# A directional convolution on 8 cores: the mix in four column groups, and another order of work for the first images

## The chip, the cores and the metric

The kernel runs on the 8 cores of one Trainium2 chip. Each core computes 16 of the 128 images, all of them on its own. A time is the device time of one execution in microseconds, that of the slowest core. The profile is of one execution, on its slowest core (core 6). Engines are named as in the profile: PE (TensorE, matmuls), PEld (its weight loads), DVE (VectorE), ACT (ScalarE), POOL (GpSimd), SP (SyncE, which here only issues DMAs).

## The reference

The input x is (128, 128, 48, 48) in float32. Per image:

```
xn = group_norm(x)                  # 32 groups of 4 channels, over 48 x 48 pixels, eps 1e-5
yc = depthwise 3x3 of xn[0:32]      # 9 taps
yh, yv, yd1, yd2 = depthwise 5-tap lines of 24 channels each: along a row, a column, two diagonals
out_cen = cen2cen @ yc + par2cen @ (yh + yv) + dia2cen @ (yd1 + yd2)
out_dir[g] = cen2dir @ yc + dir2dir @ y[g]   for the four lines g
out = x + concat(out_cen, out_dirs)
```

So there are a normalisation by mean and variance of each group, a depthwise convolution with few taps, a 128 x 128 mix of channels, and the residual.

## The kernel before, in words

**Tiling.** An image is [128 channels, 2304 pixels]. It is cut into five chunks of rows: four of 480 pixels and one of 384 (the "short chunk"). Chunk t = 5m + c is chunk c of image m, and there are T = 80 of them. Numbers are kept in two float16 parts, high and low: the normalised image, the convolution weights, the convolution's result y and the mix weights.

**One image's way.** SP loads it in two halves into one of XR = 8 slots of `images` (line 272). VectorE takes `bn_stats` of each chunk (`stats_piece`, line 461) and combines them. A small matmul with a table of group means gives the mean (`means`, line 713), VectorE makes the gap and the spread from it, a second one gives the variance (`variances`, line 718), ScalarE takes the root (`deviation`, line 405), VectorE makes scale and bias in six small steps (lines 481 to 503, ending in `norm_ready`). With these, ScalarE writes for each chunk the normalised values in float32 (`normalised_chunk`, line 379) and their float16 high part (`high_part`, line 385), and POOL the low part, which is the difference (`low_part`, line 343). When all five chunks of an image are there, nine DMAs copy `split` to `stacked` (`stack_copy`, line 255), where each channel stands on three partitions (high, high, low): copies 0 and 1 need the high parts, copy 2 the low parts. SP issues part 0 of each copy, POOL parts 1 and 2 of each (`stack_rest`, six DMAs). In the text, POOL's six are the ones that land last.

**Convolution and mix.** `conv(t)` waits for all nine copies of its image (`wait_stacked`). It runs 9 passes over the chunk, each of four matmuls that stand in four groups of 32 columns of the array (line 693). ScalarE takes y's high part from PSUM (`y_hi`, line 400), VectorE its low part (`y_lo`, line 539). `mix(t)` is three matmuls with a 128 x 128 weight (line 704). VectorE adds the residual into `images` (line 546), and SP stores half an image at a time (line 276).

**What sets the order.** Each engine's program is written out by hand, and the loops run over the same step t from 0 to 79. In step t TensorE does conv(t) and mix(t-3), and the small matmuls of a later image. ScalarE does y_hi(t), and then `normalise(i)` for every i from normalised(t) up to normalised(t+1): the chunks of images ahead. VectorE does a residual, the statistics of the chunks from measured(t) up to measured(t+1), pieces of the chain to scale and bias (`chain`, at steps counted from chain_step(m)), and y_lo(t). SP issues copies, stores and loads at the steps that its loop names, in order. An engine that waits holds up everything behind it in its program: y_hi(t) waits for conv(t), and the chunks that ScalarE is to normalise in step t stand behind it.

Before, normalised(t) is 11 chunks ahead of t in the steady part (9 to 10 in the first 14 steps); with it the last chunk of image m is normalised in step 4 for image 2, step 9 for image 3 and step 5m - 7 after that. The lines that set this:

```
return min(T, t + NORM_AHEAD, NORM_FIRST + (t if t > 1 else 0) + max(0, t - 2 * NCH - 2) // 2)   # normalised(t)
for i in range(normalised(t), normalised(t + 1)):                                                # ScalarE, after y_hi(t)
    normalise(i)
```

**The head.** Image 0 is loaded in three pieces, images 0 to 4 are measured and images 0 and 1 normalised before the loops. The low parts of image 0 are made by VectorE (2 chunks) and POOL (3). Twelve matmuls on zeros (`warm_up`, line 725) run on TensorE before there is work for it.

Of the kernel before, what the change touches and what calls it, by code (L numbers as in the profile page):

```python
# [28 lines left out]
P = 128  # L29
# [43 lines left out]
YS = 6  # L73
# [3 lines left out]
NORM_FIRST, NORM_AHEAD = 10, 11  # L77
STATS_AHEAD = 21
LOAD_AHEAD = 27
CHAIN_AHEAD = 17  # L80
LATE_MEANS = (4,)
FIRST = 4

ON_VECTOR = 2

ON_POOL = NCH + 2
EARLY_Y = 3
WARM_UP = 12
HALVES = [(0, 2), (3, NCH - 1)]
# [10 lines left out]
def build(nc, x_in, tables_in, out):  # L100
# [6 lines left out]
    with ctx:  # L107
# [29 lines left out]
        mix_hi32 = sb("mix_hi32", [P, P], F32)  # L137
# [8 lines left out]
        tap_hi32 = sb("tap_hi32", [P, TILES, PASSES], F32)  # L146
# [16 lines left out]
        weights_made = sem("weights_made")  # L163
        mix_made = sem("mix_made")
# [15 lines left out]
        stack_loaded = [sem(f"stack_loaded{s}") for s in range(ER)]  # L180
        rest_loaded = [sem(f"rest_loaded{s}") for s in range(ER)]
# [32 lines left out]
        def wait_stacked(eng, m):  # L214

            for done, n in ((stack_loaded[m % ER], COPIES), (rest_loaded[m % ER], 2 * COPIES)):
                eng.wait_ge(done, 16 * n * (m // ER + 1))

        def normalised(t):

            return min(T, t + NORM_AHEAD, NORM_FIRST + (t if t > 1 else 0) + max(0, t - 2 * NCH - 2) // 2)

        def measured(t):

            return NCH * (FIRST + 1) if t <= NCH else min(T, t + STATS_AHEAD)

        def chain_step(m):

            return NCH * m - CHAIN_AHEAD

        def chain_steps(m):

            return (3, 4, 5) if m in LATE_MEANS else (2, 4, 5)
# [27 lines left out]
        def _(sp):  # L261
# [16 lines left out]
            for k, (first, last) in enumerate(((0, 1), (2, 3), (4, 4))):  # L278
                a, b = ROW0[first] * HW, (ROW0[last] + ROWS[last]) * HW
                sp.dma_start(images[:, 0, a:b], x_d[0, :, a:b]).then_inc(first_loaded[k], 16)  # L280
                if k == 1:
                    sp.dma_start(tables[:, :], tables_in).then_inc(tables_loaded, 16)
            for m in (1, 2, 3):
                for h in range(2):
                    load(m, h)
            for copy in range(COPIES):
                stack_copy(sp, 0, copy, 0, stack_loaded[0])
            load(4, 0)
# [3 lines left out]
            for t in range(T + STORE_LAG):  # L292
# [11 lines left out]
                for m in range(FIRST + 1, B):  # L304
# [15 lines left out]
        def _(pool):  # L320
# [12 lines left out]
            def low_part(t):  # L333
# [4 lines left out]
                if t < ON_POOL:  # L338
                    pool.wait_ge(first_xn_made, t + 1 - ON_VECTOR)
                elif t < NORM_FIRST:  # L340
                    pool.wait_ge(second_xn_made, t + 1 - ON_POOL)
# [13 lines left out]
            for t in range(ON_VECTOR, NCH):  # L355
                first_normalise(t)
            for t in range(ON_VECTOR, NCH):
                low_part(t)
            stack_rest(0)
# [8 lines left out]
        def _(act):  # L368
# [39 lines left out]

            act.wait_ge(gaps_zeroed, 1)
# [17 lines left out]
            for t in range(ON_POOL, NORM_FIRST):  # L427

                if t == NORM_FIRST - 2:
                    deviation(FIRST - 2)  # L430
                normalised_chunk(t).then_inc(second_xn_made, 1)
            act.wait_ge(y_scale_made, 1)
            for t in range(T):
# [5 lines left out]
                if t == 2:  # L439
                    deviation(FIRST - 1)  # L440
# [4 lines left out]
        def _(dve):  # L445
# [8 lines left out]
            def stats_piece(m, c):  # L454
                s = m % XR
                if m == 0:
                    if c % 2 == 0:
                        dve.wait_ge(first_loaded[c // 2], 16)
# [68 lines left out]
            def first_low_part(t):  # L527
                dve.wait_ge(dve_xn_made, t + 1)
# [38 lines left out]
            def part_taps():  # L567
# [4 lines left out]
                link(nc.vector.tensor_tensor(tap_hi32[:], tap_hi16[:], tap_hi16[:], ALU.max))  # L572
                link(nc.vector.tensor_tensor(tap_lo32[:], tap_scaled[:], tap_hi32[:], ALU.subtract))
                hi, lo = tables[:, T_PART:T_PART + 1], tables[:, T_PART + 1:T_PART + 2]
                link(nc.vector.tensor_tensor(tap_part[:], tap_hi32[:], spread_over(hi), ALU.mult))
# [16 lines left out]
            def part_mix():  # L592
                w = mix_rows
                link(nc.vector.tensor_scalar(w, w, mix_inv[:, 0:1], None, ALU.mult))
                link(nc.vector.tensor_copy(mix_w16[:, 0, :], w))
                link(nc.vector.tensor_copy(mix_hi32[:], mix_w16[:, 0, :]))
                nc.vector.tensor_tensor(mix_w16[:, 1, :], w, mix_hi32[:], ALU.subtract).then_inc(mix_made, 1)
# [21 lines left out]
            stats_piece(1, 1)  # L619
            first_normalise(1)  # L620
            stats_piece(1, 2)
            first_low_part(1)
            stats_piece(1, 3)
            stats_piece(1, 4)
            channel_stats(1)
# [4 lines left out]
            for c in range(2):  # L630
                stats_piece(2, c)
            scale_and_bias(1)
            for c in range(2, NCH):
                stats_piece(2, c)
            channel_stats(2)
            mix_scales()
            part_mix()
            channel_gap(2)
            channel_spread(2)
            for c in range(2):  # L640
                stats_piece(3, c)
            scale_and_bias(2)
# [179 lines left out]
```

## Time and profile before

| | |
|---|---|
| median of 3 runs | 261.37 us (260.6 to 261.45) |
| the profiled execution | 261.26 us, its slowest core's span 259.5 us |
| spans of the 8 cores | 253.8 to 259.5 us |
| busy on the slowest core | PE 223.3, DVE 177.5, ACT 160.9, POOL 144.3 us |
| DMA | 67.90 MB per core, mean 262 GB/s |
| chain of waits, by engine | PE 80%, DMA 6%, DVE 6%, issue 3%, POOL 2%, ACT 2% |

A span runs from a core's first to its last instruction; the execution's time has 1.8 us around the slowest span. The chain of waits is followed back from the last instruction to what released each one; "issue" in it is time in which the engine waited for nothing that the profile shows, which here can be DMAs that were issued long before. Busy shares are means over a head, a steady part and a tail, with different limits.

### The profile page before, as it was taken

The page shows a single profiled execution, that of the slowest core. Times are in us where ns is not written, and L with a number is a line of the kernel's source. Part 1 is how long each engine was busy: PE and PEld are TensorE (multiplying, and loading weights), DVE is VectorE, ACT ScalarE, POOL GpSimd, SP SyncE. Part 2 cuts the span into 40 slices and gives each one's busy share as a digit, 9 for nine tenths or more (in the row PEclk, how much of TensorE's full clock was granted, in tenths as well). Part 3 has the DMA queues.
Part 4 walks back from the last instruction along what each step waited for, and adds up shares of the span by engine and source line. Part 5 has one row for each costly group of instructions (what it writes and reads, how often), then busy time and mean ns, then how long its engine had stood idle before and what let it go on. Part 6 is the DMA issues. An engine that isn't in the chain of part 4 may idle for free.

```text
span 259.5 us, 7832 instructions; the slowest of 8 cores (253.8 to 259.5 us)
## 1 busy us (share of the span) xinstructions
PE 223.3 (86%) x3196; PEld 112.1 (43%) x3196; DVE 177.5 (68%) x414; ACT 160.9 (62%) x252; POOL 144.3 (56%) x185
## 2 busy tenths in 40 slices
PE   0261096489999999999999999999999999999994
PEld 0221053135555454545454555545454544444441
DVE  2799449927867786868686868777778464545454
ACT  8052435726779777778686877777777777722220
POOL 9378529543576866575756575757484848350000
PEclk9996589959999999999999999999999999999999
DMA  6995904997198999797989897979593938485134
GB/s 156 289 323 169 380 3 136 354 324 258 72 308 312 312 390 335 308 326 303 316 339 311 327 318 315 319 319 327 207 332 136 333 138 314 155 313 227 60 124 182
DMA packets 21490, 67.90 MB, mean 262 GB/s; under 512 B 6480, under 2 KB 7376, under 8 KB 21456
## 3 DMA queue, kind: packets, MB, share of 16 engines
q1 hardware_dynamic: 13776, 52.66, 56.3%
q0 software_dynamic: 7680, 14.75, 17.6%
q8 instruction: 25, 0.41, 0.6%
q14 instruction: 9, 0.07, 0.1%
HBM read 19.05 MB, written 18.87 MB: 146 GB/s over the span
## 4 chain that ended last, share of the span: by engine, by line
PE 80%; DMA 6%; DVE 6%; issue 3%; POOL 2%; ACT 2%; SPq 0%; DVEq 0%; POOLq 0%; ACTq 0%
PE y_ps L693 58%; PE out_ps L704 20%; DMA stacked<-split 3%; DMA images<-x 3%; DVE piece_stats L461 1%; ACT split L385 1%; POOL stacked L255 1%; DVE spread L475 1%; PE stat_ps L713 1%; DVE y_sb L539 1%; PE stat_ps L718 1%; DVE images L546 1%; POOL split L343 1%; DVE norm_scale L498 0%; SPq L280 0%
## 5 line engine op out<-in xcount | busy, mean ns | idle before, releaser
L693 PE MATMUL y_ps<-stacked,conv_w 128*32 128x480 f16 (+1 forms) x2880 | 161.6, 367 | 13.3 <-DMA stacked<-split 8.5
L343 POOL TENSOR_TENSOR split<-xn_piece,split 128x480 f16<-128x480 f32 (+1 forms) x75 | 77.6, 1042 | 76.6 <-ACT split L385 68.3
L693 PEld LDWEIGHTS y_ps<-stacked,conv_w 128*32 128x32 f16 x2880 | 80.2, 97 | 78.0 <-issue 36.1
L539 DVE SCALAR_TENSOR_TENSOR y_sb<-y_ps,y_scale,y_sb 128x480 f16<-128x480 f32 (+1 forms) x80 | 55.5, 695 | 62.1 <-ACT y_sb L400 62.1
L400 ACT ACTIVATE y_sb<-y_ps,y_scale 128x480 f16<-128x480 f32 (+1 forms) x80 | 51.4, 643 | 67.3 <-PE y_ps L693 67.2
L385 ACT ACTIVATE split<-images,norm_bias,norm_scale 128x480 f16<-128x480 f32 (+1 forms) x80 | 60.1, 760 | 2.6 <-DVE norm_bias L503 2.6
L704 PE MATMUL out_ps<-y_sb,mix_w 128*128 128x480 f16 (+1 forms) x240 | 60.9, 364 | 0.0
L379 ACT ACTIVATE xn_piece<-images,norm_bias,norm_scale 128x480 f32<-128x480 f32 (+1 forms) x73 | 55.4, 760 | 0.0
L255 POOL DMA_DIRECT2D stacked<-split x96 | 52.2, 546 | 2.5 <-PE y_ps L693 0.4
L461 DVE BATCH_NORM_STATS2 piece_stats<-images 128x6 f32<-128x480 f32 (+1 forms) x80 | 49.4, 628 | 4.6 <-DMA images<-x 4.6
L546 DVE SCALAR_TENSOR_TENSOR images<-out_ps,images 128x480 f32<-128x480 f32 (+1 forms) x80 | 50.0, 628 | 0.0
L704 PEld LDWEIGHTS out_ps<-y_sb,mix_w 128*128 128x128 f16 x240 | 17.3, 98 | 38.9 <-issue 19.3
L713 PE MATMUL stat_ps<-chan_stats,tables 128*128 128x1 f32 x32 | 5.4, 238 | 15.0 <-DVE chan_stats L465 15.0
L405 ACT ACTIVATE std<-stat_ps,eps 128x1 f32<-128x1 f32 x16 | 4.0, 249 | 22.1 <-PE stat_ps L718 22.1
L713 PEld LDWEIGHTS stat_ps<-chan_stats,tables 128*128 128x128 f32 x32 | 6.4, 214 | 18.3 <-issue 11.2
L718 PEld LDWEIGHTS stat_ps<-spread,tables 128*128 128x128 f32 x32 | 6.2, 205 | 6.1 <-DVE spread L475 4.7
L718 PE MATMUL stat_ps<-spread,tables 128*128 128x1 f32 x32 | 5.3, 234 | 3.9 <-DVE spread L475 3.9
L324 POOL MEMSET stacked<- 128x5212 uint32 (+1 forms) x2 | 7.7, 3898 | 0.3 <-POOLq L812 0.3
L470 DVE TENSOR_TENSOR mean_gap<-chan_stats,stat_ps 128x1 f32<-128x1 f32 x16 | 2.4, 147 | 6.6 <-PE stat_ps L713 6.5
L475 DVE SCALAR_TENSOR_TENSOR spread<-mean_gap,chan_stats 128x1 f32<-128x1 f32 x16 | 6.2, 388 | 0.1
L329 POOL TENSOR_SCALAR images<-images,norm_scale,norm_bias 128x480 f32<-128x480 f32 (+1 forms) x3 | 2.6, 890 | 5.8 <-DVE norm_bias L503 5.8
L725 PE MATMUL out_ps<-stacked 128*96 128x480 f16 x12 | 5.0, 608 | 0.0
(41 smaller groups left out, 47.8 us busy)
## 6 DMA issues: line engine op xcount, KB each, us to landing
stacked<-split SPq DMA_DIRECT2D x48, 299.8 KB, 3.7
stacked<-split POOLq DMA_DIRECT2D x96, 149.9 KB, 5.1
images<-x SPq DMA_DIRECT2D x15, 720.0 KB, 9.3
out<-images SPq DMA_DIRECT2D x15, 720.0 KB, 7.3
images<-x SPq DMA_DIRECT2D x15, 432.0 KB, 7.8
out<-images SPq DMA_DIRECT2D x15, 432.0 KB, 4.4
images<-x SPq DMA_DIRECT2D x2, 480.0 KB, 5.8
out<-images SPq DMA_DIRECT2D x4, 240.0 KB, 2.1
```

The lines of the kernel that those rows point to most:

```text
L255: eng.dma_start(stacked[SLOTS * a + copy:SLOTS * (b - 1) + copy + 1:SLOTS, e, :, BASE:BASE + SPAN], split[SLOTS * a:SLOTS * b, n, copy // ...
L343: nc.gpsimd.tensor_tensor(rows(split[:, m % NR, 1, :], at, ROWS[c]), xn(t).rearrange("p (r w) -> p r w", w=HW), rows(split[:, m % NR, 0, : ...
L379: return nc.scalar.activation(xn(t), pixels(images[:, m % XR, :], c), ACT.Identity, bias=norm_bias[:, m % 4:m % 4 + 1], scale=norm_scale[: ...
L385: nc.scalar.activation(rows(split[:, m % NR, 0, :], ROW0[c] * PITCH, ROWS[c]), px.rearrange("p (r w) -> p r w", w=HW), ACT.Identity, bias= ...
L400: nc.scalar.activation(y_sb[:, t % YS, 0, 0:n], y_ps[:, t % YR, 0:n], ACT.Identity, scale=y_scale[:, 0:1]).then_inc(y_hi_made, 1)
L461: nc.vector.bn_stats(piece_stats[:, m % 2, c, :], pixels(images[:, s, :], c)).then_inc(stats_made, 1)
L539: nc.vector.scalar_tensor_tensor(y_sb[:, t % YS, 1, 0:n], y_ps[:, t % YR, 0:n], y_scale[:, 0:1], y_sb[:, t % YS, 0, 0:n], ALU.mult, ALU.su ...
L546: nc.vector.scalar_tensor_tensor(px, out_ps[:, t % OR, 0:ROWS[c] * HW], 1.0 / Y_SCALE, px, ALU.mult, ALU.add).then_inc(added, 1)
L693: mm = nc.tensor.matmul(y_ps[WIDE * j:WIDE * (j + 1), t % YR, 0:ROWS[c] * HW], conv_w16[:, j, k, :], rows(stacked[:, m % ER, j, :], BASE + ...
L704: mm = nc.tensor.matmul(out_ps[:, t % OR, 0:n], mix_w16[:, w, :], y_sb[:, t % YS, y, 0:n], start=(k == 0), stop=(k == 2))
L713: nc.tensor.matmul(stat_ps[:, 2 * (m % 2):2 * (m % 2) + 1], group_mean, chan_stats[:, m % 2, 0:1], start=True, stop=True).then_inc(group_m ...
L718: nc.tensor.matmul(stat_ps[:, 2 * (m % 2) + 1:2 * (m % 2) + 2], group_mean, spread[:, :], start=True, stop=True).then_inc(group_var_made, 1)
```

## The change

It has two parts.

**Mix in column groups.** Each of the three matmuls of a mix becomes four, one for each group of 32 output channels, in the same column groups as the convolution. The matmuls for means and variances stay as they are.

**The order of the first images.** Tables are loaded through ScalarE's queue. Image 0's load pieces are chunks 0, 1 to 2 and 3 to 4. VectorE measures only image 0 before it normalises, then makes low parts 0 to 2, the weight tables and the mix scales, and only then measures image 1; images 2 to 5 are measured and get their statistics in the first steps of the loop. ScalarE makes chunk 4's float32 values, issues the six rest copies of image 0 in POOL's place, and scales the mix table. Its y_hi(0) to y_hi(2) stand among the chunks of image 1. The chunks ahead come from a list, NORMALISED, and after it are 9 or 10 ahead: the last chunk of an image is normalised in step 8 for image 2, 11 for image 3, 5m - 5 for images 4 to 6 and 5m - 6 later. Loads of later images come 22 steps ahead instead of 27, statistics 18 instead of 21. Two copies of a float16 table back to float32 go away, as the subtraction now reads float16.

```diff
-NORM_FIRST, NORM_AHEAD = 10, 11
-STATS_AHEAD = 21
-LOAD_AHEAD = 27
-CHAIN_AHEAD = 17
-FIRST = 4
+NORMALISED = [10, 10, 10, 10, 10, 10, 12, 13, 14, 16, 17, 18, 20, 21, 22, 23, 25]
+NORM_AHEAD = 9
+MEASURED = [11, 13, 15, 17, 19, 20, 21, 22, 24, 25, 26, 28, 29]
+STATS_AHEAD = 18
+LOAD_AHEAD = 22
+CHAIN_STEP = {2: 1, 3: 4, 4: 8, 5: 12}
+CHAIN_AHEAD = 14
+FIRST = 2
...
+PIECES = [(0, 0), (1, 2), (3, 4)]
...
         def normalised(t):
-            return min(T, t + NORM_AHEAD, NORM_FIRST + (t if t > 1 else 0) + max(0, t - 2 * NCH - 2) // 2)
+            return NORMALISED[t] if t < len(NORMALISED) else min(T, t + NORM_AHEAD + (1 if t >= 6 * NCH else 0))
...
+            act.dma_start(tables[:, :], tables_in).then_inc(tables_loaded, 16)
...
             for t in range(NCH):
                 high_part(t)
+            normalised_chunk(NCH - 1).then_inc(second_xn_made, 1)
+            for copy in range(2):
+                for part in (1, 2):
+                    stack_copy(act, 0, copy, part, first_rest_loaded)
+            act.wait_ge(y_scale_made, 1)
+            nc.scalar.activation(mix_rows, mix_rows, ACT.Identity, scale=mix_inv[:, 0:1]).then_inc(mix_scaled, 1)
+            act.wait_ge(mix_scaled, 1)
+            nc.scalar.activation(mix_w16[:, 0, :], mix_rows, ACT.Identity).then_inc(mix_scaled, 1)
+            for part in (1, 2):
+                stack_copy(act, 0, 2, part, first_rest_loaded)
             deviation(1)
+            y_hi(0)
             place_free(1)
-            for t in range(NCH, NORM_FIRST):
+            for t in range(NCH, NCH + 3):
                 high_part(t)
+            y_hi(1)
+            for t in range(NCH + 3, 2 * NCH):
+                high_part(t)
+            normalised_chunk(ON_POOL).then_inc(second_xn_made, 1)
+            y_hi(2)
+            for t in range(ON_POOL + 1, 2 * NCH):
                 normalised_chunk(t).then_inc(second_xn_made, 1)
-            for t in range(T):
+            for t in range(EARLY_Y, T):
...
             scale_and_bias(0)
-            stats_piece(1, 0)
             dve.wait_ge(norm_ready, 1)
-            first_normalise(0)
-            first_low_part(0)
...
+            for t in range(2):
+                first_normalise(t)
+                first_low_part(t)
+            first_low_part(2)
             for j in range(TILES):
                 weight_table(j)
+            mix_scales()
+            for c in range(NCH):
+                stats_piece(1, c)
+            channel_stats(1)
+            part_mix()
             channel_gap(1)
             channel_spread(1)
...
                 for k, (w, y) in enumerate(((0, 0), (1, 0), (0, 1))):
-                    mm = nc.tensor.matmul(out_ps[:, t % OR, 0:n], mix_w16[:, w, :], y_sb[:, t % YS, y, 0:n],
-                                          start=(k == 0), stop=(k == 2))
+                    for j in range(TILES):
+                        own = slice(WIDE * j, WIDE * (j + 1))
+                        mm = nc.tensor.matmul(out_ps[own, t % OR, 0:n], mix_w16[:, w, own], y_sb[:, t % YS, y, 0:n],
+                                              start=(k == 0), stop=(k == 2))
```

## Rows read from the trace of the kernel before

**Rows 1.** The page's first line: span and the cores' range

```profile
span 259.5 us, 7832 instructions; the slowest of 8 cores (253.8 to 259.5 us)
```

**Rows 2.** The page's 40 slices of 6.5 us: busy tenths, TensorE's clock in tenths

```profile
PE   0261096489999999999999999999999999999994
...
PEclk9996589959999999999999999999999999999999
```

**Rows 3.** Chain of waits, 47 to 60 and 119 to 136: start us, us, what

```profile
48.24 4.85 issue
53.09 3.79 PE y_ps L693 x36
...
119.59 1.62 PE y_ps L693 x35
...
129.53 0.59 PE out_ps L704 x3
130.13 1.99 PE y_ps L693 x35
132.12 0.71 PE out_ps L704 x3
132.83 1.62 PE y_ps L693 x35
134.45 0.71 PE out_ps L704 x3
135.16 0.12 PE stat_ps L713 x2
```

**Rows 4.** Groups of instructions by line: count, busy us, mean ns, idle before

```profile
L693 PEld LDWEIGHTS y_ps<-stacked,conv_w 128*32 128x32 f16 x2880 | 80.2, 97 | 78.0 <-issue 36.1
...
L461 DVE BATCH_NORM_STATS2 piece_stats<-images 128x6 f32<-128x480 f32 (+1 forms) x80 | 49.4, 628 | 4.6 <-DMA images<-x 4.6
```

**Rows 5.** Timeline, ScalarE 56 to 67 and 129 to 139, POOL 133 to 139

```profile
56.93 0.66 ACT L400 ACTIVATE y_sb<-y_ps,y_scale 128x480 f16<-128x480 f32 x1 [6.43 <-PE y_ps L693]
...
60.58 0.66 ACT L400 ACTIVATE y_sb<-y_ps,y_scale 128x480 f16<-128x480 f32 x1 [1.63 <-PE y_ps L693]
...
65.97 0.66 ACT L400 ACTIVATE y_sb<-y_ps,y_scale 128x480 f16<-128x480 f32 x1 [0.57 <-PE y_ps L693]
...
132.21 0.66 ACT L400 ACTIVATE y_sb<-y_ps,y_scale 128x480 f16<-128x480 f32 x1 [0.57 <-PE y_ps L693]
...
134.14 0.89 POOL L343 TENSOR_TENSOR split<-xn_piece,split 128x384 f16<-128x384 f32 x1 [1.31 <-ACT split L385]
134.97 3.42 POOL L255 DMA_DIRECT2D stacked<-split  x6
```

**Rows 6.** Line 255 on POOL, copies of images 1, 8 and 14: duration, first and last start

```profile
L255 POOL DMA_DIRECT2D stacked<-split x6: 537/537/606, 39.4 to 42.2; - x6
DMA to landing us min/median/max: 2.3/8.4/10.8
...
L255 POOL DMA_DIRECT2D stacked<-split x6: 537/539/575, 135.0 to 137.9; - x6
DMA to landing us min/median/max: 3.3/5.4/6.5
...
L255 POOL DMA_DIRECT2D stacked<-split x6: 538/538/575, 214.5 to 217.3; - x6
DMA to landing us min/median/max: 3.9/4.8/5.2
```

**Rows 7.** Windows of one image: us, busy of five engines, PEclk, DMA share, GB/s

```profile
86.50:99.75 13.25, 13.25 (x207) 6.76 (x199) 10.03 (x25) 9.97 (x16) 9.69 (x14) 1.00 1.00 357
126.30:139.50 13.20, 13.20 (x204) 6.75 (x199) 9.98 (x25) 9.97 (x16) 8.32 (x12) 1.00 0.94 325
```

**Rows 8.** Timeline, ScalarE 14 to 17 and VectorE 24.4 to 26

```profile
14.12 3.42 ACT L385 ACTIVATE split<-images,norm_bias,norm_scale 128x480 f16<-128x480 f32 x5 [1.44 <-DVE norm_bias L503]
...
24.69 0.16 DVE L503 SCALAR_TENSOR_TENSOR norm_bias<-stat_ps,norm_scale 128x1 f32<-128x1 f32 x1
```

More of the change, by code:

```diff
@@ L163, in build @@
         weights_made = sem("weights_made")
+        mix_scaled = sem("mix_scaled")
         mix_made = sem("mix_made")
@@ L214, in wait_stacked @@
         def wait_stacked(eng, m):
-            for done, n in ((stack_loaded[m % ER], COPIES), (rest_loaded[m % ER], 2 * COPIES)):
-                eng.wait_ge(done, 16 * n * (m // ER + 1))
+            eng.wait_ge(stack_loaded[m % ER], 16 * COPIES * (m // ER + 1))
+            eng.wait_ge(first_rest_loaded if m == 0 else rest_loaded[m % ER],
+                        16 * 2 * COPIES * (m // ER + (1 if m % ER or m == 0 else 0)))
         def normalised(t):
-            return min(T, t + NORM_AHEAD, NORM_FIRST + (t if t > 1 else 0) + max(0, t - 2 * NCH - 2) // 2)
+            return NORMALISED[t] if t < len(NORMALISED) else min(T, t + NORM_AHEAD + (1 if t >= 6 * NCH else 0))
         def measured(t):
-            return NCH * (FIRST + 1) if t <= NCH else min(T, t + STATS_AHEAD)
+            return MEASURED[t] if t < len(MEASURED) else min(T, t + STATS_AHEAD)
         def chain_step(m):
-            return NCH * m - CHAIN_AHEAD
+            return CHAIN_STEP[m] if m in CHAIN_STEP else NCH * m - CHAIN_AHEAD
         def chain_steps(m):
-            return (3, 4, 5) if m in LATE_MEANS else (2, 4, 5)
+            return (2, 3, 4) if m < 4 else (1, 2, 3) if m == 4 else (1, 3, 4)
         def normalised_step(m):
@@ L276, in store @@
                 sp.dma_start(half(out_d[m, :, :], h), half(images[:, m % XR, :], h)).then_inc(stored[m % XR][h], 16)
-            for k, (first, last) in enumerate(((0, 1), (2, 3), (4, 4))):
+            for k, (first, last) in enumerate(PIECES):
                 a, b = ROW0[first] * HW, (ROW0[last] + ROWS[last]) * HW
                 sp.dma_start(images[:, 0, a:b], x_d[0, :, a:b]).then_inc(first_loaded[k], 16)
-                if k == 1:
-                    sp.dma_start(tables[:, :], tables_in).then_inc(tables_loaded, 16)
-            for m in (1, 2, 3):
+            for m in (1, 2):
                 for h in range(2):
                     load(m, h)
+            load(3, 0)
             for copy in range(COPIES):
                 stack_copy(sp, 0, copy, 0, stack_loaded[0])
+            load(3, 1)
             load(4, 0)
@@ L303, in _ @@
                             store(m, h)
-                for m in range(FIRST + 1, B):
+                for m in range(LOADED, B):
                     for h in range(2):
@@ L337, in low_part @@
                 pool.wait_ge(hi_made, t + 1)
[L338 to L341, printed above, removed]
+                if t in (2, 3):
+                    pool.wait_ge(first_xn_made, t - 1)
+                elif t == NCH - 1:
+                    pool.wait_ge(second_xn_made, 1)
+                elif t < ON_POOL:
+                    pool.wait_ge(first_xn_made, 3 + t - NCH)
+                elif t < 2 * NCH:
+                    pool.wait_ge(second_xn_made, 2 + t - ON_POOL)
                 at = ROW0[c] * PITCH
@@ L354, in _ @@
                 pool.wait_ge(stack_zeroed[e], ZEROED[e])
-            for t in range(ON_VECTOR, NCH):
+            for t in (2, 3):
                 first_normalise(t)
@@ L456, in stats_piece @@
                 if m == 0:
-                    if c % 2 == 0:
-                        dve.wait_ge(first_loaded[c // 2], 16)
+                    for k, (first, _) in enumerate(PIECES):
+                        if c == first:
+                            dve.wait_ge(first_loaded[k], 16)
                 elif c in (HALVES[0][0], HALVES[1][0]):
@@ L527, in first_low_part @@
             def first_low_part(t):
-                dve.wait_ge(dve_xn_made, t + 1)
+                if t < 2:
+                    dve.wait_ge(dve_xn_made, t + 1)
+                else:
+                    dve.wait_ge(first_xn_made, 1)
                 dve.wait_ge(hi_made, t + 1)
@@ L592, in part_mix @@
             def part_mix():
[L593 to L597, printed above, removed]
+                dve.wait_ge(mix_scaled, 2)
+                nc.vector.tensor_tensor(mix_w16[:, 1, :], mix_rows, mix_w16[:, 0, :], ALU.subtract).then_inc(mix_made, 1)
             for n in range(NR):
```

68 lines of the change are left out of this document (7 added, 61 removed).

## The prediction

> **What bounds the kernel now.** I read the spans first [rows 1]: the slowest core took 259.5 us, the fastest 253.8, with the same work on each, so they differ by stalls. Then the busy tenths of TensorE and its clock in 40 slices [rows 2]: nine in nearly every slice from about 58 us on, holes before that. The chain of waits says the same in order [rows 3]. It has "issue" for 4.85 us from 48.24, then the convolution of chunk 5 (image 1's first) in 3.79 us, and from there on TensorE alone: 1.99 us of convolution and 0.71 us of mix per chunk, chunk after chunk. Two convolutions of an image's short chunk stand at 119.59 and 132.83: 13.24 us per image. The 4.85 us is the wait for the stacked copies of image 1: the last of them was issued at 42.2 and landed 10.8 us later, at 53.0 [rows 6], and the convolution started at 53.09. So two things make the time: TensorE's work per chunk, and the moments at which an image's copies have landed.
>
> The busy shares of the other engines don't bind (10.0 us of 13.2 on VectorE and ScalarE, [rows 7]), but the DMA engines are near full: share 0.94 at 325 GB/s in one image, 1.00 at 357 in another [rows 7].
>
> **Part 1: mix in column groups.** A chunk of 480 columns takes 1.99 + 0.71 = 2.70 us; with the short one's 1.62 and the mix's 0.59 for 384 columns it is 2.21 [rows 3]. Both hold 12 passes (9 of convolution, 3 of mix), so 96 columns in 12 passes cost 0.49 us, a pass of 480 columns 0.204 us (2.4 GHz), and 12 of them 2.45. The other 0.25 us of a chunk is spent around the passes, and I put most of it down to the two turns from column groups to the full array and back. The change makes the mix of column groups too, so both turns go. Gain: between 0 (if the 0.25 belongs to each group of matmuls, whatever its tiling) and 0.25; I take 0.22, for a small part stays with each pass. The matmuls for mean and variance stay on the full array. Each costs 0.12 us now, from the end of a mix at 135.16 to the next convolution [rows 3], behind a mix that is full too; afterwards it has both turns to itself, 0.32. An image then takes 13.25 - 5 x 0.22 + 2 x 0.20 = 12.55 us: 0.7 less, and 1.1 less for the last image, which has no statistics.
>
> The four groups need 12 weight loads per mix where 3 did. Convolution's 36 loads of 97 ns [rows 4] lie beside its 36 matmuls, which together take 1.99 us [rows 3], so I cost the loads at nothing. The Trainium skill's page "TensorE: Matmul & The Clock Gate", section "Part 3: Packing small matmuls — row/col tiling", has a rule against it: a weight load overlaps running matmuls only when its row group differs, and column groups share all their rows. By that rule the 12 loads would stand in line; the trace of the convolution doesn't agree (36 x 97 ns alone is 3.5 us, more than its whole 1.99).
>
> **Part 2: the head up to image 1.** Removed ahead of image 0's normalisation: one cast of 0.2 us and, behind it, a statistics piece of 0.65 us on VectorE. Added: the last piece of the load now holds two chunks, so one more statistics piece (0.6) comes after it. Norm 0 stays where it was, at about 14.1 [rows 8]. ScalarE's five high parts end at 17.5 [rows 8]. Low parts are shared by three engines: POOL has two in place of three, VectorE three, which ends them near 19.4 instead of 20.4. ScalarE issues four of the six rest copies at 18.3 to 20.5 (0.54 us each, as POOL's [rows 6]), then waits for the mix scales (VectorE: 19.4, weight tables 1.5, scales 0.7: 21.6), and issues the last two at 22.4 and 22.9, hardly before POOL's last in the kernel before. But less stands in the queues ahead of them, and most copies are already landed; I take 3.5 to 4 us to landing instead of 8.5. Image 0 could start at 26.5 to 27 instead of 31.9.
>
> That gain doesn't reach image 1. VectorE now measures image 1 (5 x 0.63, [rows 4]) only behind the mix scales: 21.6 + 3.1 + 0.3, then mean, variance, deviation and six small steps: norm 1 at about 28.1, before 24.7 [rows 8]. ScalarE's queue holds y_hi(0) ahead of image 1's high parts, and that waits for convolution 0, which starts at 27 at the low clock and ends near 30.9. Behind it stand 3 y_hi, 5 high parts and 3 float32 copies: 3 x 0.65 + 8 x 0.68 = 7.4, so 38.3, and POOL's last low part (0.9) ends at 39.2 to 39.8. POOL's six copies of image 1 start at 39.5, as now [rows 6]. From POOL's first issue to the last landing took 13.6 us for this image (39.45 to 53.0), with three load pieces of later images issued beside it (SP's queue has them right behind image 1's copies); 9.4 for image 8 (135.0 to 137.9 + 6.5) and about 7.9 for image 14, when loads are over [rows 6]. The change leaves two such pieces beside image 1: I take 10.9, so convolution 5 starts at 50.4, 2.7 us earlier than now (bounds 7.9 and 13.6: 47.4 to 53.1).
>
> **Part 3: how late an image is normalised.** This decides the forecast. In step t of its loop ScalarE does y_hi(t), which waits for convolution t, and then the chunks from normalised(t) up to normalised(t+1). Image m's copies can only be made when its last chunk is through, so they hang on one y_hi. Before, image 2's is y_hi(4), image 3's y_hi(9), every later one's y_hi(5m-7). After, by the list NORMALISED: image 2's is y_hi(8), image 3's y_hi(11), images 4 to 6 y_hi(5m-5), later ones y_hi(5m-6).
>
> From that y_hi to the last landing, for image 8: y_hi at 132.21, its last low part at 134.14, POOL's first copy at 134.97 [rows 5], landed by 144.4 [rows 6]. That is 2.8 + 9.4 = 12.2 us; I use 12.1. Images 3 and 4 have two chunks in that step, which adds two ScalarE passes of 0.75: 13.6. What TensorE has left to do meanwhile: before, seven chunks less one convolution, 16.2 us, so the copies landed 4 us early. After, for images 7 and up, six chunks less one convolution: 0.47 + 12.55 = 13.0 us; just enough. Images 4 to 6: 10.5. Image 3: 0.47 + 3 chunks and two statistics, 8.1. Image 2: 0.47 + one short chunk and its statistics, 3.0. TensorE waits for the rest:
>
> From the first convolution of one image to the next one's, instead of 13.25:
> - Image 1 to 2: the restart is at the low clock, as now (1.2 GHz, [rows 2]); y_hi(8) comes 12.9 us after convolution 5 (53.09 to 65.97, [rows 3, 5]), 12.75 with the cheaper mixes. 12.75 + 12.1 = 24.85. The kernel before had 12.9 + 3.0 = 15.9. Cost 9.0.
> - Image 2 to 3: a wait of 9 us lets the clock fall again. y_hi(11) is the second of its image: 60.58 - 53.09 = 7.5, less 0.2. 7.3 + 13.6 = 20.9. Cost 7.6.
> - Image 3 to 4: the wait was 5 us, low clock again: y_hi(15) after 56.93 - 53.09 = 3.85 [rows 5]. 3.85 + 13.6 = 17.45. Cost 4.2.
> - Images 4 to 5 and 5 to 6: waits near 2 us, full clock: 1.99 + 0.15 + 12.1 = 14.25. Cost 1.0 each.
> - Image 6 to 7: -0.7. Images 8 to 11: -0.4 each, as 13.0 us won't always do with the DMA engines full [rows 7]. Images 12 to 15: -0.7 each. The last: -1.1.
>
> **Sum**, on the profiled execution's own 261.26 us (1.8 outside the span): -2.7 + 9.0 + 7.6 + 4.2 + 2.0 - 0.7 - 1.6 - 2.8 - 1.1 = +13.9, so 275.2. That execution lies 0.1 below the median of the runs, 261.37. Forecast 275.3 us, 5% slower. Edits left at nothing: tables loaded through ScalarE's queue (it only clears room in SP's), the two mix-table passes on ScalarE (ahead of convolution 0's end anyway), loads 22 instead of 27 steps ahead (stores release the slots earlier than either, and the statistics that need them are later too).
>
> **Rivals.**
> Copies land much faster while TensorE waits (faster than before). The place is the landing of POOL's six copies, the price 12.1 us above. With 7.9 instead of 9.4 and 10.9, the sum is -5.7 + 7.3 + 5.8 + 2.6 and then -0.7 per image: +1.2, 262.5, about no change. Only below 7.4 us from first issue to last landing does it turn faster. With 6.3, halfway to the floor of 2.9 for the issues and 2.3 for the shortest landing [rows 6], the waits at images 4 to 6 vanish and the total is -7.0 + 6.0 + 4.5 - 9.5 = -6, 255. For: image 14, with a quieter queue, is already faster than image 8. Against: even that one shows nothing near 6.
> DMA saturation. The 325 GB/s of one image in 13.2 us become 342 in 12.55, between the two rows of [rows 7]. If landings lengthen by 1 to 1.5 us, images 2 to 6 pay 5 to 7 more and images 7 to 11 about 0.7 each: 283. Against: the long waits of the head thin the traffic.
> Column groups give nothing (the 0.25 stays): the 0.7 per image is lost but the copies are less late: 275.2 + 7 = 282.
> Weight loads in line: 12 x 0.097 - 0.2 per chunk, times 80: 77 us more, over 340. The rule on row groups named above would do this.
>
> **How the numbers follow.** A measurement here can tell 0.3% (0.8 us) from no change. Chances: the forecast 0.62 (its own range 270 to 281: 0.9 us more or less on five landings), saturation 0.13, no gain from column groups 0.05, loads in line 0.01; quiet landings around 262.5 have 0.08 (0.03 of it within 0.3%), and faster landings 0.11. So slower 0.86, same 0.03, faster 0.11. The range 263 to 285 leaves out the fast rival and the extreme one.
>
> **What would show it.** Mix in twelve matmuls and about 2.48 us per long chunk; the first convolution near 27 and the sixth near 50; "issue" or copies in the chain just before convolutions 10 (about 9 us), 15 (5), 20, 25 and 30 (2 each), with the clock down after the first two; y_hi(8) followed by image 2's last high part and POOL's copies. It is wrong if convolution 10 starts less than 6 us after convolution 9 has ended, if POOL's six copies land within 7 us of the first issue, or if chunks still take 2.70 us.

## The result and the profile after

The changed kernel takes 301.03 us (median of 4 runs, 298.2 to 302.44) against 261.41 us for the kernel before: a ratio of 1.151, 95% interval 1.142 to 1.160. It is slower, as forecast, but by 39.6 us where 13.9 were forecast, and outside the stated range (263 to 285). The profiled execution took 302.44 us, with a span of 300.6 us on its slowest core, now core 2.

The page answers to [rows 1] and [rows 2] with these lines: the span, busy times, the tenths of TensorE in 40 slices (now 7.5 us each), its clock in tenths, and the DMA engines.

```profile
span 300.6 us, 9269 instructions; the slowest of 8 cores (291.4 to 300.6 us)
...
PE 226.3 (75%) x3916; PEld 150.8 (50%) x3916; DVE 180.2 (60%) x411; ACT 162.3 (54%) x255; POOL 139.2 (46%) x177
...
PE   0521682596297199396894999798989999999994
...
PEclk9985598599589579689796899999999999999999
```

TensorE's busy time has hardly moved (223.3 to 226.3 us), and so have those of the others. What has grown is idle time between, up to the 22nd slice and a little from the 26th to the 30th, and with it the stretches at the low clock (5 and 6 in `PEclk`, up to the 22nd slice).

The chain of waits around images 1 and 2 (start us, us, what) shows both parts of the change in a few lines; it answers to [rows 3].

```profile
49.70 6.63 issue
56.33 3.79 PE y_ps L681 x36
...
61.31 0.31 PE stat_ps L703 x2
61.62 1.99 PE y_ps L681 x35
63.61 0.61 PE out_ps L694 x12
...
72.82 6.10 DMA stacked<-split
78.92 2.06 issue
80.98 1.36 PE y_ps L681 x8
```

A mix (line 694) is twelve matmuls in 0.61 us where it was three in 0.71, and in the steady part the convolution takes 1.87 where it was 1.99. The row of a statistics step takes 0.31 instead of 0.12, and the convolution behind it 1.99 again. The forecast's reason, that the step now turns the array to full and back by itself, fits this; no run shows it by itself. But then the chain leaves TensorE: ScalarE normalises image 2's last chunk at 69.54, the copies land, and convolution 10 starts at 80.98 at the low clock. ScalarE's timeline shows what that chunk stood behind, y_hi(8) at 68.98 (it answers to [rows 5]):

```profile
68.98 0.66 ACT L411 ACTIVATE y_sb<-y_ps,y_scale 128x480 f16<-128x480 f32 x1 [0.35 <-PE y_ps L681]
69.54 0.70 ACT L390 ACTIVATE xn_piece<-images,norm_bias,norm_scale 128x384 f32<-128x384 f32 x1
70.14 0.70 ACT L396 ACTIVATE split<-images,norm_bias,norm_scale 128x384 f16<-128x384 f32 x1
```

The first convolutions of the images on core 2, and the landing of the last copy after POOL's first issue, against the forecast:

| image | first convolution, us | since the one before | forecast | landing | forecast |
|---|---|---|---|---|---|
| 0 | 33.0 | | 26.5 to 27 | | |
| 1 | 56.3 | 23.3 | 23.5 | 11.0 | 10.9 |
| 2 | 81.0 | 24.65 | 24.85 | 9.2 | 9.3 |
| 3 | 104.4 | 23.4 | 20.9 | 12.7 | 9.3 |
| 4 | 125.1 | 20.7 | 17.45 | 12.6 | 9.3 |
| 5 | 143.6 | 18.45 | 14.25 | 11.4 | 9.3 |
| 6 | 162.3 | 18.8 | 14.25 | 12.4 | 9.3 |
| 7 | 177.3 | 15.0 | 12.55 | 10.6 | |
| 8 to 11 | 191.8 to 233.3 | 14.0 each | 12.85 | 12.1 to 13.3 | |
| 12 to 15 | 246.0 to 282.7 | 12.4 each | 12.55 | 8.5 to 9.8 | |

In every image from 1 to 6 and from 8 to 11 on this core the first convolution starts 0.1 us after the last landing. The difference to the forecast (27.2 us for the profiled execution) is 5.9 us up to image 1, all of it from image 0, then 2.5, 3.25, 4.2, 4.5, 2.4 and 4.5 us (images 8 to 11 together). Image 2 came as forecast.

The landings of image 2's and image 4's copies by the lines for POOL's copies (durations, first and last start, time to landing), as in [rows 6]:

```profile
L263 POOL DMA_DIRECT2D stacked<-split x6: 537/538/575, 71.7 to 74.5; - x6
DMA to landing us min/median/max: 3.3/5.4/6.4
...
L263 POOL DMA_DIRECT2D stacked<-split x6: 537/538/575, 112.4 to 115.3; - x6
DMA to landing us min/median/max: 3.8/5.4/9.7
```

And what SP issued beside image 4's copies, from its timeline (284 is a store, 280 a load):

```profile
111.60 1.84 SPq L263 DMA_DIRECT2D stacked<-split  x3
113.49 1.34 SPq L284 DMA_DIRECT2D out<-images  x1
114.88 0.92 SPq L280 DMA_DIRECT2D images<-x  x1
116.70 0.56 SPq L284 DMA_DIRECT2D out<-images  x1
117.31 1.31 SPq L280 DMA_DIRECT2D images<-x  x1
```

In the kernel before the same stretch of image 8, whose landing of 9.4 us I had taken for all, looks like this:

```profile
134.15 1.20 SPq L255 DMA_DIRECT2D stacked<-split  x2
135.40 0.58 SPq L276 DMA_DIRECT2D out<-images  x1
136.08 0.83 SPq L255 DMA_DIRECT2D stacked<-split  x1
136.96 1.63 SPq L272 DMA_DIRECT2D images<-x  x1
139.36 0.61 SPq L276 DMA_DIRECT2D out<-images  x1
140.01 1.66 SPq L272 DMA_DIRECT2D images<-x  x1
```

The two stretches are nearly alike. Counted from POOL's first copy (134.97 before, 112.43 after), a store, a load, a store and a load follow at 0.4, 2.0, 4.4 and 5.0 us before, and at 1.1, 2.5, 4.3 and 4.9 us after. So the times of issue don't tell the 9.4 us of the one from the 12.6 us of the other. The DMA engines were full in both. From POOL's first issue to the last landing, before and after (columns of [rows 7]):

```profile
134.97:144.36 9.39, 9.39 (x145) 4.83 (x148) 6.63 (x15) 7.17 (x13) 6.43 (x10) 1.00 0.97 330
...
112.43:125.02 12.59, 7.77 (x148) 5.09 (x148) 7.71 (x20) 7.18 (x12) 7.52 (x11) 0.90 0.95 322
```

9.39 us at 330 GB/s are 3.1 MB, 12.59 us at 322 are 4.1 MB. The copies' own bytes are the same, so 1 MB more of other transfers went through before the last copy had landed. Image 8 was also only one value of the kernel before: on the same core the landings of its images 2 to 11 took 8.7 to 11.3 us. That was a reading, not yet a proof: the four pieces could be a bystander. The first experiments put it to the test.

### The profile page after: what moved, and what is told of

It reads as the page before. It is cut to its first block, busy times and chain, and to the rows that moved or that the text cites. A ratio compares the mean times of both kernels' runs of the same rounds, so it can differ in the third digit from the quotient of the medians.

```text
span 300.6 us, 9269 instructions; the slowest of 8 cores (291.4 to 300.6 us)
## 1 busy us (share of the span) xinstructions
PE 226.3 (75%) x3916; PEld 150.8 (50%) x3916; DVE 180.2 (60%) x411; ACT 162.3 (54%) x255; POOL 139.2 (46%) x177
## 4 chain that ended last, share of the span: by engine, by line
PE 61%; DMA 14%; issue 11%; ACT 6%; DVE 2%; ACTq 2%; SPq 1%; POOL 0%; DVEq 0%; POOLq 0%
PE y_ps L681 46%; PE out_ps L694 13%; DMA stacked<-split 11%; ACT split L396 3%; DMA images<-x 2%; ACTq L263 2%; ACT xn_piece L390 1%; ACT y_sb L411 1%; PE stat_ps L703 1%; PE stat_ps L708 1%; SPq L263 1%; DVE images L571 1%; POOL split L355 0%; DVE y_sb L564 0%; DVE piece_stats L483 0%
## 5 line engine op out<-in xcount | busy, mean ns | idle before, releaser
L681 PE MATMUL y_ps<-stacked,conv_w 128*32 128x480 f16 (+1 forms) x2880 | 173.1, 382 | 49.1 <-issue 42.1
L681 PEld LDWEIGHTS y_ps<-stacked,conv_w 128*32 128x32 f16 x2880 | 102.1, 100 | 96.0 <-issue 65.2
L694 PE MATMUL out_ps<-y_sb,mix_w 128*32 128x480 f16 (+1 forms) x960 | 67.6, 369 | 0.1
L263 POOL DMA_DIRECT2D stacked<-split x90 | 48.9, 546 | 2.6 <-issue 0.3
L694 PEld LDWEIGHTS out_ps<-y_sb,mix_w 128*32 128x32 f16 x960 | 38.0, 100 | 13.7 <-issue 3.1
L703 PEld LDWEIGHTS stat_ps<-chan_stats,tables 128*128 128x128 f32 x32 | 5.2, 203 | 26.2 <-DVE chan_stats L487 14.1
L520 DVE SCALAR_TENSOR_TENSOR norm_scale<-newton 128x1 f32<-128x1 f32 x16 | 8.0, 501 | 0.1
L708 PE MATMUL stat_ps<-spread,tables 128*128 128x1 f32 x32 | 6.5, 274 | 1.9 <-DVE spread L497 1.9
L337 POOL TENSOR_SCALAR xn_piece<-images,norm_scale,norm_bias 128x480 f32<-128x480 f32 x2 | 1.5, 741 | 8.5 <-DVE norm_bias L525 8.5
L337 POOL TENSOR_SCALAR images<-images,norm_scale,norm_bias 128x480 f32<-128x480 f32 x2 | 2.4, 1180 | 5.6 <-DVE norm_bias L525 5.6
## 6 DMA issues: line engine op xcount, KB each, us to landing
stacked<-split POOLq DMA_DIRECT2D x90, 149.9 KB, 5.7
stacked<-split ACTq DMA_DIRECT2D x6, 149.9 KB
```

The source lines that it names most:

```text
L263: eng.dma_start(stacked[SLOTS * a + copy:SLOTS * (b - 1) + copy + 1:SLOTS, e, :, BASE:BASE + SPAN], split[SLOTS * a:SLOTS * b, n, copy // ...
L681: mm = nc.tensor.matmul(y_ps[WIDE * j:WIDE * (j + 1), t % YR, 0:ROWS[c] * HW], conv_w16[:, j, k, :], rows(stacked[:, m % ER, j, :], BASE + ...
L694: mm = nc.tensor.matmul(out_ps[own, t % OR, 0:n], mix_w16[:, w, own], y_sb[:, t % YS, y, 0:n], start=(k == 0), stop=(k == 2))
L703: nc.tensor.matmul(stat_ps[:, 2 * (m % 2):2 * (m % 2) + 1], group_mean, chan_stats[:, m % 2, 0:1], start=True, stop=True).then_inc(group_m ...
L708: nc.tensor.matmul(stat_ps[:, 2 * (m % 2) + 1:2 * (m % 2) + 2], group_mean, spread[:, :], start=True, stop=True).then_inc(group_var_made, 1)
```

## The experiments

The theory: (1) how late ScalarE normalises an image, set by the list NORMALISED, makes nearly all of the loss; (2) the landing of the copies is longer than before because stores and loads share the DMA engines with them; (3) column groups are a gain by themselves. Rivals: the rest of the new head, or the spread statistics, lose the time; DMA landings are slow by themselves, or the queues limit the rate whatever the order; column groups press the queues and bring nothing.

**Column groups alone** (`e1_mix_only`), on the kernel before:

```diff
-                    mm = nc.tensor.matmul(out_ps[:, t % OR, 0:n], mix_w16[:, w, :], ...
+                    for j in range(TILES):
+                        own = slice(WIDE * j, WIDE * (j + 1))
+                        mm = nc.tensor.matmul(out_ps[own, t % OR, 0:n], mix_w16[:, w, own], ...
```

> The kernel before with the mix in column groups alone. If column groups take off both turns between convolution and mix (0.7 us per image, seen as 2.48 us per long chunk) and the copies still land 2 to 4 us early, as they did by 4 us before: 250 to 252 us. If the shorter images press the DMA queues so that the copies become late by themselves: 256 or more, with waits in front of convolutions 5m. If column groups give nothing: 261.

Measured: 255.33 us, ratio 0.978 (0.975 to 0.981). From its chain of waits in the steady part, a chunk of 1.87 + 0.61 = 2.48 us and a statistics step:

```profile
129.90 1.87 PE y_ps L693 x36
131.78 0.61 PE out_ps L706 x12
...
134.49 0.31 PE stat_ps L715 x2
```

An image takes 12.77 us where 13.25 were, and 11.75 once the statistics are over. Without statistics an image of the kernel before took 13.02 us (its last ones), so the column groups give (13.02 - 11.75) / 5 = 0.25 us per chunk, and each of an image's two statistics steps costs (12.77 - 11.75) / 2 = 0.51 us where it cost (13.25 - 13.02) / 2 = 0.12.

The gain is 6 us and not 9 to 11: 0.5 per image instead of 0.7, and on its slowest core image 3 waits for its copies (its first convolution starts 0.1 us after they have landed). Images 5 to 8 lose 2.0 us more on that core, in short stops of TensorE for which the profile shows no wait. So (3) holds, with a smaller size.

**The new order without column groups** (`e2_order_only`): the changed kernel with the three full matmuls of the mix back.

> The changed kernel with the mix on the full array again. If the landing of the copies sets the time from image 2 to 11, a longer mix only shortens TensorE's waits: about 301 plus 0.7 for images 12 to 15 and 1.1 for the last, 303 to 306. If work and waits add up: 312. If the column groups themselves slowed the changed kernel: under 298.

Measured: 307.38 us, ratio 1.176 (1.171 to 1.181). The column groups are worth some 6 us in the changed kernel too; I had set 303 to 306 for landings that swallow part of it, and 312 for plain addition. The value lies between, so this run doesn't separate the two sharply. It does say that the loss is in the new order, loads and head included: 46 us.

**SP holds its stores and loads** (`e3_hold`), in SP's loop of the changed kernel:

```diff
                     if i == 0:
-                        for copy in range(2):
+                        for copy in range(COPIES):
                             stack_copy(sp, m, copy, 0, stack_loaded[m % ER])
-                    if i == 1:
-                        stack_copy(sp, m, 2, 0, stack_loaded[m % ER])
+                        wait_stacked(sp, m)
```

> The changed kernel, but SP issues its three copies of an image together and then waits until all nine have landed before it goes on to stores and loads. Theory: the copies land late (12 to 13 us after POOL's first issue for images 3 to 11, where 9.4 was expected) because SP issues up to four pieces of stores and loads (2.3 MB) right beside them. Then landings fall to 8 to 9 us, images 3 to 6 come 3 us earlier each, images 7 to 11 run at TensorE's 12.6: about 280. Rival: the landing is slow by itself (POOL's issues, the copies' own bytes, all engines waiting alike): landings stay over 11 and the time is 300 or more, as loads now come late too.

Measured: 288.32 us, 12.7 less than the changed kernel. Image 4's copies on POOL and what SP did after its own three:

```profile
L263 POOL DMA_DIRECT2D stacked<-split x6: 537/537/575, 103.7 to 106.5; - x6
DMA to landing us min/median/max: 5.0/5.3/5.9
```

```profile
102.83 1.83 SPq L263 DMA_DIRECT2D stacked<-split  x3
112.51 0.35 SPq L284 DMA_DIRECT2D out<-images  x1
```

The longest landing of one copy is 5.9 us where it was 9.7, and from the first issue image 4 takes 8.8 us where it took 12.6. On its slowest core images 2 to 6 follow in 22.6, 18.2, 15.2, 14.9 and 14.65 us, instead of 24.65, 23.4, 20.7, 18.45 and 18.8. So (2) holds for these. Part of this gain is the clock's: the waits are shorter, and the first convolutions of images 3 to 6 take 2.1 to 2.2 us, at full clock, instead of 3.4 to 4.1. The other side came too, for later images: held loads are late, and VectorE waits for them (between 150 and 205 us, its own waits):

```profile
DVE piece_stats L482 <- DMA images<-x: 8.1, 7, 2.3
```

Images 7 to 11 took 12.8 to 16.4 us, which is why the run stayed above the 280 expected. Here the hold paid only where the queues had room later.

**Stores without their bytes** (`e4_small_stores`): each store moves 48 columns of its half image, with all its waits, so most of the result is never written.

```diff
-                sp.dma_start(half(out_d[m, :, :], h), half(images[:, m % XR, :], h)).then_inc(stored[m % XR][h], 16)
+                sp.dma_start(half(out_d[m, :, :], h)[:, 0:HW],
+                             half(images[:, m % XR, :], h)[:, 0:HW]).then_inc(stored[m % XR][h], 16)
```

> The changed kernel, but each store writes only the first of its rows of pixels (48 of 1440 or 864), so nearly all of the 18.9 MB written per core is left out; all waits and issues stay. Theory of traffic: landings of images 3 to 11 fall by the stores' share of what stands beside the copies (1152 of about 4100 KB, so from 12.5 to 9 or 10 us), 285 to 290. Rival that the landing is slow by itself: 299 to 302.

Measured: 286.13 us, 14.9 less. Nothing but bytes was taken away. POOL's six copies of image 4:

```profile
L263 POOL DMA_DIRECT2D stacked<-split x6: 537/538/575, 109.8 to 112.7; - x6
DMA to landing us min/median/max: 3.6/4.1/6.2
```

Landing from the first issue is 9.0 us for image 4, as expected, but 10.6 to 11.3 for images 3, 5 and 6, against 11.4 to 12.7. Two different ways of clearing the queues beside the copies give the same kind of gain; a landing that is slow by itself would have given none.

**Farther ahead from image 6 on** (`e5_ahead`): statistics, loads and the chain to scale and bias are moved earlier as in the kernel before, and

```diff
-            return NORMALISED[t] if t < len(NORMALISED) else min(T, t + NORM_AHEAD + (1 if t >= 6 * NCH else 0))
+            if t >= 21:
+                return min(T, {21: 30, 22: 32, 23: 33, 24: 35}.get(t, t + 11))
+            return NORMALISED[t] if t < len(NORMALISED) else t + NORM_AHEAD
```

> The changed kernel, but from image 6 on ScalarE is as far ahead as in the kernel before (last chunk of an image in step 5m - 7 instead of 5m - 5 or 5m - 6), with statistics 21 and loads 27 steps ahead from image 7. Theory (lateness of the normalisation makes the waits): images 2 to 5 as they are, images 6 and later have 16 us to hide a landing of 12 to 16 us, so their periods fall from 14.0 to 18.8 us to TensorE's 12.6: 301 - 6 (image 6) - 8 (images 7 to 11) = 286 to 289. Rival (the DMA queues are simply full, and limit the rate whatever the order): periods of images 7 to 11 stay at 13.5 or more and the time is 295 or more.

Measured: 289.32 us, 11.7 less. On its slowest core image 6 follows in 14.1 us and images 7 to 12 in 12.76 to 12.77 each, with TensorE alone in the chain: here the first convolutions of images 8 and 9, 12.77 us apart.

```profile
181.82 1.99 PE y_ps L685 x35
...
194.59 1.53 PE y_ps L685 x24
```

Landings of images 6 to 12 are still 8.4 to 11.3 us from the first issue, but hidden. So the queues don't limit the rate of the steady part, at 12.77 us per image.

**Image 0's copies ahead of the loads** (`e6_loads_behind`), in SP's head of the changed kernel:

```diff
                 stack_copy(sp, 0, copy, 0, stack_loaded[0])
+            wait_stacked(sp, 0)
             load(3, 1)
```

> The changed kernel, but SP issues the second half of image 3 and image 4 only when image 0's nine copies have landed. Theory: image 0's six rest copies, issued by ScalarE at 17.4 to 23.9, took 9 us to land because 1.6 MB of loads were issued at 19.7 to 22.1. Then they land about 4 us after the last issue, convolution 0 starts near 27 instead of 33, convolution 5 near 50.5 instead of 56.3, and the time falls by about 6 us, to 295. Rival (the copies issued by ScalarE are slow by themselves, or TensorE then waits for something else): convolution 0 stays at 31 or later, 299 or more.

Measured: 295.01 us, 6.0 less. In the chain of waits the last copy of image 0 lands in 3.31 us and convolution 0 starts at 27.79:

```profile
24.35 3.31 DMA stacked<-split
...
27.79 3.82 PE y_ps L682 x30
```

In the changed kernel the same pair was

```profile
23.88 9.02 DMA stacked<-split
...
33.03 3.81 PE y_ps L681 x31
```

Convolution 5 then comes at 49.6 (the forecast had 50.4; image 1's landing took 9.5 us here, not 10.9). So the loads beside image 0's copies make the whole miss of the head.

**The late list alone** (`e7_late_only`): the kernel before, head, mix, statistics and loads untouched, with

```diff
-            return min(T, t + NORM_AHEAD, NORM_FIRST + (t if t > 1 else 0) + max(0, t - 2 * NCH - 2) // 2)
+            late = [10, 10, 10, 10, 10, 10, 12, 13, 14, 16, 17, 18, 20, 21, 22, 23, 25]
+            return late[t] if t < len(late) else min(T, t + 9 + (1 if t >= 6 * NCH else 0))
```

> The kernel before with one edit: the chunks that ScalarE normalises in each step are those of the changed kernel's list. Head, mix, statistics and loads are as before. Theory: this edit alone makes most of the loss. Convolution 5 at 53 as before; then periods of about 24.5, 22, 19, 18 and 17.5 us for images 2 to 6 and 13.3 to 15 for images 7 to 11: 261 + 9 + 8 + 6 + 4.5 + 4 + 5 = 295 to 300. Rival (the statistics spread over the first steps and the new head lose the time): under 275.

Measured: 300.25 us, ratio 1.150 (1.142 to 1.157), just above what was expected. One line makes nearly all of the loss. Its periods for images 2 to 6 are 24.6, 23.0, 20.0, 19.3 and 18.4 us. The chain between images 2 and 3 has the same links as in the changed kernel:

```profile
75.66 3.79 PE y_ps L694 x34
...
83.71 0.68 ACT split L386
...
87.58 7.55 DMA stacked<-split
95.12 3.51 issue
98.63 3.38 PE y_ps L694 x30
```

That settles (1): 38.9 us of the 46 that the new order costs without column groups. The spread statistics and the rest of the head are ruled out as the main cause, but not as a cause: 7 us remain for them, and most of these are in the head. Convolution 5 starts at 51.7 us in this run and at 56.4 in `e2_order_only`, as means over the eight cores.

**Column groups, and image 1's copies earlier** (`e8_mix_dev`). ScalarE's root of image 2's variance stood ahead of two of image 1's chunks and waited for a matmul behind convolution 0:

```diff
             for t in range(ON_POOL, NORM_FIRST):
-                if t == NORM_FIRST - 2:
-                    deviation(FIRST - 2)
                 normalised_chunk(t).then_inc(second_xn_made, 1)
+            deviation(FIRST - 2)
```

> The kernel before with the mix in column groups and one move: the root of image 2's variance (deviation) stands behind ScalarE's last float32 chunks of image 1, not ahead of two of them. It waits for a matmul that TensorE does only after convolution 0, and so held POOL's copies of image 1 to 39.5. Theory: then these are issued near 33, land by 46 and convolution 5 needs no wait: about 5 us and a restart at the low clock (1.8 to 2.4) less than the 255.3 of column groups alone: 248 to 250. Rival (image 1's copies then meet image 0's and the loads and land no earlier): 254 to 256.

Measured: 250.21 us (249.5 to 253.1), 11 us less than the kernel before in the same rounds. POOL now issues image 1's copies at

```profile
31.35 3.26 POOL L255 DMA_DIRECT2D stacked<-split  x6
```

where it was 39.4 [rows 6]. They landed at 43.7, and convolution 5 started at 46.98: no wait for copies is left there (on that core image 2's first convolution now waits 1.8 us for its own).

**The same with image 4's loads behind image 0's copies** (`e9_best`):

```diff
                 stack_copy(sp, 0, copy, 0, stack_loaded[0])
+            wait_stacked(sp, 0)
             load(4, 0)
```

> The kernel before with column groups, the later root of image 2's variance, and image 4's loads issued only when image 0's copies have landed. Theory: the 8 us that image 0's last copies took beside those loads become about 4, so convolution 0 starts near 27 instead of 30.7 and everything behind it comes 3 us earlier: 246 to 248 us, against 250.2 without the last edit. Rival (VectorE, which works on statistics without a gap up to 50 us, sets the pace there): 249.5 to 251, or slower, as image 4 is then measured later.

Measured: 248.12 us, ratio 0.949 (0.946 to 0.952), the fastest of all. The last copy of image 0 lands 2.9 us after its issue, and convolution 0 starts at 26.1. It comes 4.6 us earlier than in the run before, but the whole only 2 us: image 1's copies again meet loads (13.6 us from the first issue to the last landing) and its first convolution waits for them, at 45.6.

**Three remedies on the changed kernel** (`e10_three`): the hold for images 2 to 5, farther ahead from image 6, image 0's copies first.

> The changed kernel with three edits together: SP holds stores and loads until an image's copies have landed (images 2 to 5 only), ScalarE as far ahead as before from image 6 on, and image 0's copies land ahead of the loads of images 3 and 4. If the causes are what the single edits showed and don't overlap, their gains add up: hold 16 us (periods of images 2 to 5 in the held kernel against the changed one's: 24.65 - 22.6, 23.4 - 18.2, 20.7 - 15.2, 18.5 - 14.9), ahead 12, loads 6: 301 - 34 = 267. If they share the same loss, or if the hold makes the loads late: 272 or more.

Measured: 270.03 us, ratio 1.033 (1.030 to 1.037). The three take back 31.0 of the 39.6 us, against 34 if the single gains added up. What is left is mainly the lateness for images 2 to 5, which the hold shortens but can't remove: image 2 still needs 22.9 us.

## Why the forecast was wrong in size

The mechanism was the forecast's likeliest case: an image's copies hang on one y_hi of ScalarE, and TensorE waits for the rest. The late list alone costs 38.9 us. Three terms of the sum were too small: the landing of image 0's last copies, the landing for images 3 and later, and the restarts of images 4 to 6, put at full clock. Step by step:

- Column groups: the gain per chunk was 0.25 us for the 0.22 taken. A statistics step costs 0.51 us for the 0.32 taken: its own row is 0.31, and the rest lies in the matmuls around it. 5 x 0.03 less and 2 x 0.19 more make an image 12.77 us and not 12.55, so 0.5 is gained per image instead of 0.7. The Trainium skill's page "TensorE: Matmul & The Clock Gate", section "Part 3: Packing small matmuls — row/col tiling", says that a weight load overlaps running matmuls only when its row group differs. The trace doesn't agree: the mix's twelve loads, of 100 ns each, lie beside its twelve matmuls in 0.61 us in all.
- Image 0: the step that failed first. I put its last copies' landing at 3.5 to 4 us, reasoning that less stood ahead of them. It was 9.0, where the kernel before had 8.5. The loads of images 3 and 4 are issued at 19.7 to 22.1, before the last two copies go out, and share the engines with them; with those loads behind, the landing is 3.3. The last copy was also issued 1 us later than forecast, at 23.9. This is 5.9 us at image 1. The Trainium skill's page "DMA: Bandwidth & Descriptors", section "Issuing engines are not separate DMA queues", says that DMAs of the scalar, sync and GpSimd engines run on the same 16 engines and interleave; the run agrees: ScalarE's queue gave its copies no way past SP's loads.
- Image 1's landing, 11.0 us for 10.9, and image 2's whole period, 24.65 for 24.85: right.
- The landing for images 3 and later: the term that was mis-sized most. I took 9.3 to 9.4 us from image 8 of the kernel before [rows 6] for all. It was 11.4 to 12.7 for images 3 to 6, and 12.1 to 13.3 for images 8 to 11. The landing is no constant of the copies: it depends on what goes through the engines beside them, and for image 4 it fell to 9.0 us without the stores' bytes and to 8.8 with stores and loads held. One row was too little to take it from, as images 2 to 11 of the kernel before spread over 8.7 to 11.3 us. The late list alone gives the longer landings too (11.9 to 12.5 us for images 3 to 6 in `e7_late_only`).
- The clock at images 4 to 6: the sum has waits "near 2 us, full clock" for images 4 to 5 and 5 to 6, and TensorE's own pace for 6 to 7. But TensorE waited 4.9, 3.3 and 4.5 us for the copies of images 4, 5 and 6, and started again at the low clock each time. Images 5 and 6:

```profile
140.27 3.29 issue
143.56 3.44 PE y_ps L681 x33
...
157.90 4.45 issue
162.34 3.79 PE y_ps L681 x34
```

The first convolutions of the three took 4.1, 3.4 and 3.8 us, where one at full clock takes 2.0. That is some 2.1, 1.5 and 2.2 us in the periods of images 5, 6 and 7; image 7 didn't wait for its copies at all. Images 3 to 11 together make 21.4 us of the miss: some 6 of it is the clock, the rest goes with the landings.
- The restarts at the low clock of images 1 to 3 came as forecast (3.79 us for the first convolution).
- The rival "DMA saturation" had the longer landings, but with 1 to 1.5 us where 2.1 to 3.4 were measured for images 3 to 6 (and its terms add up to 284 to 286, not 283). It also had a wrong reason for the head ("the long waits thin the traffic"). The mean traffic was thin, 200 GB/s in image 4's period, but the engines were full for as long as the copies were landing (share 0.95, as shown above).

```profile
104.41:125.11 20.70, 15.19 (x245) 8.71 (x246) 11.10 (x28) 11.30 (x18) 9.43 (x12) 0.83 0.59 200
```

(This window of core 2, the 20.7 us from image 3's first convolution to image 4's, has the columns of [rows 7].)

What stays open: why 1 MB more goes through ahead of the last copy after the change, when the stores and loads are issued at nearly the same distances as before; and by how much each of store and load lengthens a landing. Leaving out the stores' bytes and holding both gave 14.9 and 12.7 us, but the second also made loads late, so they can't be set against each other. Loads without their bytes were not tried.

## What to carry to other kernels

When a step is moved in a program that each engine runs in order, find the last wait on which its result hangs, and count what the bound engine has left to do from there: for image 2, four steps later turned copies that were in time into a wait of 8 us. Take a transfer's time from many rows, not from one, and give it their spread: here nearly the same neighbours in the queues went with 9.4 us and with 12.6. A mean bandwidth far under the peak says nothing of a burst. For every wait that the change makes, ask at which clock the engine starts again. Of two changes in one, run each alone: here one gave 6 us and the other lost 46.

## What I had not expected of the hardware

From POOL's first issue to the last landing an image's copies took 5.8 us at best (image 0 in the fastest kernel, with image 4's loads held back) and 14.1 at worst (image 1 with column groups alone, with loads beside it), on the slowest cores and with the same bytes. And a DMA of 149.9 KB that landed in 3.3 us with the loads held back took 9.0 with three loads (432, 720 and 432 KB) issued from another engine's queue in the 4 us before it.
